# Another order for the steps of an attention loop and four routing units instead of three in the tail behind it

## The chip, the cores and the metric

The kernel runs on one core of a Trainium2 chip. The metric is the device time of one execution in microseconds (us), as the median over runs. A profile of one execution shows what each engine does: PE is TensorE (PEld its weight loads), DVE is VectorE, ACT is ScalarE, POOL is GpSimd, and SP is SyncE, which here issues most of the transfers.

## What is computed

A token attention, a channel attention and a mixture of eight experts follow one another on 8 batches of 256 tokens with 128 features. Cut to what matters:

```python
x = x + attn(layernorm(x))            # (8, 256, 128)
x = x + ffn(layernorm(x))

def token_diffusion(x):               # 16 heads of 8
    qk, v = x @ Wqk, x @ Wv
    logits = (2 * qk @ qk.T - q2[:, None] - q2[None, :]) / sqrt(8) * tau
    return softmax(logits) @ v @ Wo
def channel_diffusion(x):             # the same over channels: 8 groups of 16, qk and v transposed
    ...
def attn(x):
    x = x + token_diffusion(layernorm(x)) * gamma1
    return x + channel_diffusion(layernorm(x)) * gamma2
def ffn(t):                           # 2048 tokens, 8 experts, 512 hidden
    prob = softmax(t @ switch_w + switch_b)
    e = argmax(prob)
    return (gelu(t @ w1[e] + b1[e]) @ w2[e] + b2[e]) * max(prob)
```

## The kernel before

Every engine has its own program, written out by hand in the order in which it runs; semaphores join them. So an engine that waits holds up all that stands behind it.

**The loop.** `step(b, p)` runs for b = 0 to 7, one batch each. A step has eight logits groups (`logits(b, p, 0..7)` on TensorE, two heads each), eight exponentials (`exps`, ScalarE) and four groups that apply them to the values (`pv`, TensorE, into bank 4). The logits use two pairs of banks in turn, so `logits(b, p, j)` waits until exps j-2 has been read. Between these stand pieces of the neighbouring batches:

- for batch n = b+2: `normT` (TensorE turns the normalised tokens xh into bank aux[0]), `evac_hT` (ScalarE, into hT), `project_qv` (TensorE), `evac_qv` (ScalarE, into qs and vs), `squares` and `sum_pieces` (GpSimd), `pieces` (VectorE, splits keys and queries into bf16 parts in stackA and stackB). SP then transposes the two stacks by DMA (lines 362 and 367); the logits of step b+2 wait for both.
- for batch b+3: `normalise` (VectorE, writes xh).
- for batch m = b-1: `evac_pv` (ScalarE, into oT), `oT_back` (TensorE, into aux[1]), `divide` (VectorE: rden, then on), `onT_` (TensorE, into aux[0]), `evac_onT` (ScalarE), `project_o` (TensorE, the output projection, other half of aux[0]), `residual1` (VectorE, writes x1).

VectorE's order within a step is divide(b-1), pieces(b+2), normalise(b+3), residual1(b-1). TensorE's `normT(n)` waits for xh and for `x1_ready`, since `residual1` reads the bank that it shares with it. TensorE's order in a step is logits 0, 1, pv 3 of the batch before, logits 2, normT, logits 3, pv 0, project_qv, logits 4, oT_back, logits 5, pv 1, logits 6, 7, onT_, pv 2, project_o.

**The tail.** The channel attention and the router work on four units of two batches (four tiles of 128 tokens each). For each unit u TensorE runs `x2T` (turn), `project_c`, `gram_dots` and `gram_sums` (channel logits), `value_T`, `attn_wo`, `apply_c`, `rowsT` and `router`. VectorE runs `mask_and_max`, `over_sum`, `result` (the new x), `stats3` (statistics of the third layernorm). GpSimd runs `square_qc`, `both_inputs` and `rsqrt3`, ScalarE the copies `copy_...` between them, the exponentials `exp_c`, and `norm3`, which writes the normalised tokens. Then come the routes: `route` (logits of the experts), `exp_r`, `choose` (one-hot of the best), `probability`, the counts of earlier tokens by matmuls (`ranks_of_earlier`, `ranks`), and `place` (each token's row in its expert's region). There are three routes: unit 0, units 1 and 2 together, unit 3 (`ROUTES`, line 191).

GpSimd scatters the tokens, one indirect transfer for each of 16 tiles (`scatter`, line 519), into a table in memory. When all have landed, and zero rows (`pad_rows`, line 338, four transfers on SP and four on ScalarE) behind each expert's tokens too, 23 expert tiles are read back and worked off, two layers each.

The lines that set the order of GpSimd's work before the scatters are these:

```python
            rsqrt3(0)
            square_qc(3)
            rsqrt3(1)
            rsqrt3(2)

            pool.wait_ge(s("ids_ready"), 1)
            pool.wait_ge(s("prob_ready"), 1)
            pool.wait_ge(s("pos_ready"), 1)
            pool.wait_ge(s("tn_act"), 1)
            scatter(0, range(0, UT))
```

`keep_busy` issues matmuls whose results nobody reads, into bank 7.

## Time and profile before

| | us |
|---|---|
| median of 3 runs (lowest and highest) | 216.36 (216.25, 217.65) |
| the profiled execution | 215.49 |
| its span from first to last instruction | 213.7 |
| TensorE busy | 178.2 (83%) |
| ScalarE busy | 136.0 (64%) |
| VectorE busy | 133.5 (62%) |
| GpSimd busy | 98.3 (46%) |

The span has four stretches: the start to about 22 us, the eight attention steps to about 107, the tail with the channel attention, the routes and the scatters to about 163, and the expert tiles to the end. The busy shares are means over stretches with different limits; what an edit in one stretch is worth is read from that stretch. The granted clock of TensorE was 1.00 of its upper level, 2.4 GHz, in every stage from 32 to 165 us.

### The profile page before, as it was taken

Reading aid. Unit: us, or ns where it says so; the run is one execution under the profiler, and the core shown is the slowest. Engines: PE = TensorE matmul, PEld = TensorE weight load, DVE = VectorE, ACT = ScalarE, POOL = GpSimd, SP = SyncE. Lnnn points to the kernel's source line nnn. Section 1 sums busy time; section 2 is a strip of 40 time slices with the busy share of each in tenths; the row PEclk is TensorE's granted clock in tenths of the full one; section 3 lists DMA queues with packets and bytes.
Section 4 is the critical chain, followed back from the end, with each engine's and each line's share of the span. In section 5 each row is a group of like instructions: output and inputs, shape, how many; then the busy total and the mean of one; then the engine's idle time right before and its main releaser. Section 6 shows DMA issues by size and latency. Waiting matters only on the chain.

```text
span 213.7 us, 5335 instructions
## 1 busy us (share of the span) xinstructions
PE 178.2 (83%) x1749; PEld 132.7 (62%) x1749; DVE 133.5 (62%) x490; ACT 136.0 (64%) x237; POOL 98.3 (46%) x162
## 2 busy tenths in 40 slices
PE   0185787979898989898999997897896999999980
PEld 0054343434444444454689986797794999999970
DVE  3569977484747565958235889738702667667651
ACT  2124869898999989889746656513322677877740
POOL 6751518341514142645225344778820354445551
PEclk9999889999999999999999999999999999999996
DMA  4700095959495869698000000222834443333100
GB/s 102 196 0 2 0 175 107 240 98 198 93 205 98 201 83 214 95 235 270 0 3 2 0 3 0 74 102 87 263 79 123 113 110 101 88 108 92 37 8 0
DMA packets 45308, 21.40 MB, mean 100 GB/s; under 512 B 32077, under 2 KB 43344, under 8 KB 45281
## 3 DMA queue, kind: packets, MB, share of 16 engines
q1 hardware_dynamic: 42480, 17.23, 37.1%
q0 software_dynamic: 1504, 3.17, 4.7%
q10 hardware_dynamic: 1296, 0.67, 1.3%
q8 instruction: 14, 0.23, 0.4%
q14 instruction: 14, 0.11, 0.2%
HBM read 9.36 MB, written 4.81 MB: 66 GB/s over the span
## 4 chain that ended last, share of the span: by engine, by line
PE 46%; DVE 28%; POOL 9%; DMA 7%; issue 6%; ACT 1%; SPq 1%; POOLq 1%; DVEq 0%; ACTq 0%
PE psum L1540 9%; PE psum L1531 9%; PE psum L1247 7%; POOL slots L519 5%; PE psum L1234 3%; DMA arena<-stackA 3%; PE psum L1219 2%; PE psum L1257 2%; DVE x L845 2%; DVE xh L849 2%; DMA slots<-rec,pos 2%; DVE bn L823 2%; POOL rr L424 2%; DMA xin<-in_x 2%; PE psum L1298 1%
## 5 line engine op out<-in xcount | busy, mean ns | idle before, releaser
L602 ACT ACTIVATE arena<-psum 128x1024 f32<-128x1024 f32 x64 | 63.7, 1034 | 5.1 <-PE psum L1234 4.4
L579 POOL DMA_INDIRECT out<-arena x23 | 22.6, 983 | 31.3 <-DVE arena L1190 31.3
L1247 PE MATMUL psum<-arena,vaug 128*32 128x256 f32 x512 | 35.1, 393 | 0.2 <-ACT oT L618 0.2
L1234 PE MATMUL psum<-arena 64*128 64x256 bf16 x256 | 23.4, 274 | 2.9 <-ACT arena L602 2.2
L1540 PE MATMUL psum<-w2s,hj 128*128 x184 | 24.5, 276 | 1.0 <-ACT hj L762 1.0
L1179 DVE TENSOR_TENSOR hpre<-psum,b1j 128x512 f32<-128x512 f32 x23 | 15.9, 692 | 14.8 <-PE psum L1531 14.7
L1531 PE MATMUL psum<-tTj,w1j 128*128 128x128 f32 x184 | 24.3, 275 | 0.0
L1540 PEld LDWEIGHTS psum<-w2s,hj 128*128 128x128 f32 x184 | 22.4, 192 | 1.4 <-issue 1.4
L1531 PEld LDWEIGHTS psum<-tTj,w1j 128*128 128x128 f32 x184 | 22.3, 192 | 0.0
L762 ACT ACTIVATE hj<-hpre 128x512 f32<-128x512 f32 x23 | 14.5, 630 | 12.1 <-DVE hpre L1179 12.1
L1247 PEld LDWEIGHTS psum<-arena,vaug 128*32 128x32 f32 x512 | 13.6, 110 | 12.4 <-issue 6.5
L1367 PE MATMUL psum<-ident 128*128 128x128 f32 x152 | 19.1, 280 | 0.9 <-POOL tick L522 0.8
L1234 PEld LDWEIGHTS psum<-arena 64*128 64x128 bf16 x256 | 8.1, 94 | 18.1 <-ACT arena L602 9.5
L1367 PEld LDWEIGHTS psum<-ident 128*128 128x128 f32 x152 | 17.8, 192 | 1.5 <-POOL tick L522 1.2
L519 POOL DMA_INDIRECT slots<-rec,pos x16 | 16.8, 1049 | 3.9 <-issue 3.9
L1210 PE MATMUL psum<-ident,xh 128*128 128x128 f32 x16 | 3.8, 326 | 14.1 <-DVE xh L849 10.3
L909 DVE RECIPROCAL rden<-psum 128x32 f32<-128x32 f32 x8 | 2.8, 354 | 19.9 <-PE psum L1257 19.9
L769 ACT ACTIVATE w1j<-w1s 128x512 f32 x23 | 14.3, 628 | 0.9 <-issue 0.6
L484 POOL TENSOR_TENSOR sq<-qs 128x256 f32<-128x256 f32 x8 | 4.9, 612 | 21.4 <-ACT qs L595 21.4
L1219 PE MATMUL psum<-wqkv,hT 128*128 128x256 f32 x32 | 11.5, 494 | 1.6 <-ACT hT L612 1.6
L1186 DVE TENSOR_TENSOR zj<-psum,b2b 128x128 f32<-128x128 f32 x23 | 6.7, 290 | 8.9 <-PE psum L1540 8.9
L1210 PEld LDWEIGHTS psum<-ident,xh 128*128 128x128 f32 x16 | 2.0, 160 | 15.8 <-issue 9.5
(208 smaller groups left out, 349.5 us busy)
## 6 DMA issues: line engine op xcount, KB each, us to landing
arena<-slots SPq DMA_DIRECT2D x23, 129.0 KB, 2.1
w1s<-in_w SPq DMA_DIRECT2D x8, 256.0 KB, 3.5
w2s<-in_w SPq DMA_DIRECT2D x8, 256.0 KB, 3.4
xin<-in_x SPq DMA_DIRECT2D x1, 768.0 KB, 7.7
slots<-padrec SPq DMA_DIRECT2D x5, 129.0 KB, 3.6
slots<-padrec ACTq DMA_DIRECT2D x4, 129.0 KB, 3.6
b2b<-in_b SPq DMA_DIRECT2D x1, 512.0 KB, 5.8
out<-arena POOLq DMA_INDIRECT x23
```

Source lines behind the costliest of these rows:

```text
L519: pool.indirect_dma_start(slots[:, :], bass.IndirectOffsetOnAxis(ap=pos[:, k:k + 1], axis=0), rec[:, k, :], None).then_inc(s("sorted"), 16)
L579: pool.indirect_dma_start(out_rows, bass.IndirectOffsetOnAxis(ap=recj[:, j, IDENT:].bitcast(I32), axis=0), oj[:, j, :], None, bounds_check ...
L602: act.activation(expo[j % 4][:, :, :, :].rearrange("p t e n -> p t (e n)"), lg_view(j % 2), ACT.Exp).then_inc(s("exp_ready"), 1)
L762: act.activation(hj[k % 2][:, :, :], hpre[k % 2][:, :, :], ACT.Gelu_apprx_tanh)\
L769: act.activation(w1j[k][:, :], w1s[:, bass.ds(ex, 1), :].rearrange("p e f -> p (e f)"), ACT.Copy)\
L1179: dve.tensor_tensor(hpre[k % 2][:, :, :], banks[2 + k % 2][:, :].rearrange("p (f t) -> p f t", f=FT), at_j(b1j, j).unsqueeze(2) .broadcast ...
L1219: i = pe.matmul(bank[:, t * 2 * D:(t + 1) * 2 * D], hT[:, t * P:t * P + P], wqkv[:, :], start=True, stop=True)
L1234: i = pe.matmul(logit_banks[j % 2][e][:, t * N:t * N + N], keysT[p][rows, t, j, :], qrysT[p][rows, :, j, :], start=True, stop=True)
L1247: i = pe.matmul(pv_bank[32 * jj:32 * jj + 32, half * N:half * N + N], vaug[p][:, t, 4 * g + jj, :], expo[(2 * g + jj // 2) % 4][:, jj % 2, ...
L1367: pe.matmul(banks[7][:, 0:P], ident[:, :], ident[:, :], start=True, stop=True)
L1531: i = pe.matmul(banks[2 + k % 2][:, f * P:f * P + P], w1j[k][:, f * P:f * P + P], tTj[k % 2][:, :], start=True, stop=True)
L1540: i = pe.matmul(banks[4 + k % 2][:, 0:D], hj[k % 2][:, f, :], w2s[:, bass.ds(ex, 1), f, :].rearrange("p e d -> p (e d)"), start=(f == 0), ...
```

## The change

In the loop: the first logits of step b+1 are issued at the end of step b, ahead of the output projection; logits 4 go ahead of `project_qv`, and ScalarE's `evac_qv` behind exps 4; `onT_` goes ahead of logits 7. `normT` writes aux[1] instead of aux[0] and waits for `on_ready` instead of `x1_ready`; in return `oT_back`, which writes aux[1] too, waits until ScalarE has read hT.

In the tail: four routes, one for each unit, with a fourth bank for the ranks. The order of all four engines is written anew. On GpSimd, unit 0's first two scatters go ahead of `rsqrt3(2)`, the other two behind it; unit 1's four go ahead of `rsqrt3(3)`. On VectorE, unit 0 is placed ahead of `stats3(2)`; on ScalarE, `norm3(0)` and `norm3(1)` stand together behind `copy_qc(3)`. The matmuls of `keep_busy` write another bank.

The diff, with lines that only follow from these left out:

```diff
@@ -188,8 +188,8 @@
         sqc = [early[:, 1, :]] + [expo_all[:, u * UX:u * UX + UX] for u in range(1, UNITS)]
         unit_bank = [banks[7], banks[0], banks[1], banks[2]]
         value_bank = [banks[7], banks[3], banks[3], banks[3]]
-        ROUTES = ((0, UT), (UT, 3 * UT), (3 * UT, TILES))
-        rank_bank = [banks[4], banks[5], banks[6]]
+        ROUTES = tuple((UT * u, UT * u + UT) for u in range(UNITS))
+        rank_bank = [banks[4], banks[5], banks[6], banks[7]]
...
@@ -544,29 +544,30 @@
             square_qc(1)
             both_inputs(6)
             square_qc(2)
-            both_inputs(7)
             rsqrt2(2, 3 * UT, TILES)
             rsqrt3(0)
+            rsqrt3(1)
+            both_inputs(7)
             square_qc(3)
-            rsqrt3(1)
+
+            pool.wait_ge(s("ids_ready"), 1)
+
+            def unit_placed(u):
+
+                pool.wait_ge(s("prob_ready"), u + 1)
+                pool.wait_ge(s("pos_ready"), u + 1)
+                pool.wait_ge(s("tn_act"), u + 1)
+
+            unit_placed(0)
+            scatter(0, range(0, 2))
             rsqrt3(2)
-
-            pool.wait_ge(s("ids_ready"), 1)
-            pool.wait_ge(s("prob_ready"), 1)
-            pool.wait_ge(s("pos_ready"), 1)
-            pool.wait_ge(s("tn_act"), 1)
-            scatter(0, range(0, UT))
-            pool.wait_ge(s("prob_ready"), 2)
-            pool.wait_ge(s("pos_ready"), 2)
-            pool.wait_ge(s("tn_act"), 2)
-            scatter(1, range(UT, 2 * UT - 1))
+            scatter(0, range(2, UT))
+            unit_placed(1)
+            scatter(1, range(UT, 2 * UT))
             rsqrt3(3)
-            scatter(1, range(2 * UT - 1, 2 * UT))
-            pool.wait_ge(s("tn_act"), 3)
+            unit_placed(2)
             scatter(2, range(2 * UT, 3 * UT))
-            pool.wait_ge(s("prob_ready"), 3)
-            pool.wait_ge(s("pos_ready"), 3)
-            pool.wait_ge(s("tn_act"), 4)
+            unit_placed(3)
             scatter(3, range(3 * UT, TILES))
...
@@ -609,7 +610,7 @@
 
                 act.wait_ge(s("xT_ready"), n + 1)
                 ge(act, s("qv_ready"), n)
-                act.activation(hT[:, :], aux[0][:, 0:N], ACT.Identity, bias=cols[:, 1:2], scale=cols[:, 0:1])\
+                act.activation(hT[:, :], aux[1][:, 0:N], ACT.Identity, bias=cols[:, 1:2], scale=cols[:, 0:1])\
                    .then_inc(s("hT_ready"), 1)
 
...
@@ -683,11 +684,11 @@
                 if has_second(b):
                     evac_hT(b + 2)
                 exps(b, 3)
-                if has_second(b):
-                    evac_qv(b + 2)
                 if b == B - 1:
                     copy_h2T(0)
                 exps(b, 4)
+                if has_second(b):
+                    evac_qv(b + 2)
                 exps(b, 5)
...
@@ -717,35 +718,36 @@
 
             copy_vT(0)
             copy_h2T(1)
+            copy_h2T(2)
             evac_pv(B - 1)
             copy_qc(1)
-            copy_h2T(2)
+            copy_qc(2)
             exp_c(0)
-            copy_vT(1)
             evac_onT(B - 1)
-            copy_qc(2)
             copy_wp(0)
             exp_c(1)
-            copy_vT(2)
+            exp_c(2)
+            copy_vT(1)
+            copy_wp(1)
             norm2_last()
             copy_yT(0)
-            exp_c(2)
-            copy_wp(1)
+            copy_vT(2)
+            copy_wp(2)
             copy_h2T(3)
+            exp_r(0)
+            copy_yT(1)
+            copy_qc(3)
             norm3(0)
-            copy_wp(2)
-            exp_r(0)
-            copy_qc(3)
-            copy_yT(1)
+            norm3(1)
+            copy_yT(2)
+            exp_r(1)
+            exp_c(3)
+            exp_r(2)
             copy_vT(3)
-            copy_yT(2)
-            norm3(1)
-            exp_c(3)
-            exp_r(1)
+            copy_wp(3)
             norm3(2)
-            copy_wp(3)
             copy_yT(3)
-            exp_r(2)
+            exp_r(3)
             norm3(3)
             pad_rows(act, E // 2, E)
...
@@ -1063,14 +1065,8 @@
                 k, n = slice(a, b_), b_ - a
                 dve.wait_ge(s("rl_ready"), b_ // UT)
                 dve.wait_ge(s("scale3_ready"), b_ // UT)
-                if n == UT:
-                    link(dve.tensor_tensor(rl[:, k, :], unit_bank[a // UT][:, :].rearrange("p (t d) -> p t d", d=D)[:, :, 0:E],
-                                           over_e(rr[:, 1, k], n), ALU.mult))
-                else:
-                    link(dve.tensor_tensor(rl[:, k, :].rearrange("p (u t) e -> p u t e", t=UT),
-                                           psum[:, 0:2, :].rearrange("p u (t d) -> p u t d", d=D)[:, :, :, 0:E],
-                                           rr[:, 1, k].rearrange("p (u t) -> p u t", t=UT).unsqueeze(3)
-                                           .broadcast_to([P, 2, UT, E]), ALU.mult))
+                link(dve.tensor_tensor(rl[:, k, :], unit_bank[g][:, :].rearrange("p (t d) -> p t d", d=D)[:, :, 0:E],
+                                       over_e(rr[:, 1, k], n), ALU.mult))
...
@@ -1113,37 +1109,41 @@
             residual1(m)
             stats1(m)
             variance(0, mvB, 3 * UT, TILES)
+            mask_and_max(2)
             over_sum(1)
             result(0)
             shift_of(0, mvB, TILES - T, TILES, 3)
             norm2(3, range(3 * UT, TILES - T))
-            mask_and_max(2)
+            over_sum(2)
             stats3(0)
-            over_sum(2)
+            result(1)
+            stats3(1)
             shift3(0)
             route(0)
-            result(1)
-            stats3(1)
+            shift3(1)
             choose(0)
+            result(2)
             probability(0)
-            result(2)
             place(0)
-            shift3(1)
             stats3(2)
+            route(1)
             mask_and_max(3)
+            choose(1)
+            route(2)
+            over_sum(3)
+            place(1)
+            probability(1)
+            choose(2)
+            probability(2)
             shift3(2)
-            route(1)
-            over_sum(3)
-            choose(1)
-            probability(1)
-            place(1)
+            place(2)
             result(3)
             stats3(3)
-            route(2)
+            route(3)
             shift3(3)
-            choose(2)
-            probability(2)
-            place(2)
+            choose(3)
+            probability(3)
+            place(3)
...
@@ -1205,9 +1205,11 @@
         def _(pe):
             def normT(n):
                 pe.wait_ge(s("xn_ready"), n + 1)
-                ge(pe, s("x1_ready"), n - 3)
+                ge(pe, s("on_ready"), n - 3)
+                if n == 2:
+                    pe.wait_ge(s("turned_act"), 2)
                 for t in range(T):
-                    i = pe.transpose(aux[0][:, t * P:t * P + P], xh[:, t, :], ident[:, :])
+                    i = pe.transpose(aux[1][:, t * P:t * P + P], xh[:, t, :], ident[:, :])
                 i.then_inc(s("xT_ready"), 1)
...
@@ -1252,6 +1254,8 @@
             def oT_back(m):
                 pe.wait_ge(s("o_read"), m + 1)
                 ge(pe, s("on_ready"), m)
+                if m + 3 < B:
+                    pe.wait_ge(s("hT_ready"), m + 4)
                 for t in range(T):
                     for half in range(2):
                         i = pe.transpose(aux[1][:, (t * 2 + half) * P:(t * 2 + half) * P + P],
...
@@ -1405,7 +1409,8 @@
             def step(b, p):
                 nxt, last = has_next(b), has_last(b)
                 m, n = b - 1, b + 1
-                logits(b, p, 0)
+                if b == 0:
+                    logits(b, p, 0)
                 logits(b, p, 1)
                 if last:
                     pv(m, 1 - p, 3)
@@ -1416,11 +1421,11 @@
                     x2T(0)
                 logits(b, p, 3)
                 pv(b, p, 0)
+                logits(b, p, 4)
                 if has_second(b):
                     project_qv(b + 2)
                 if b == B - 2:
                     turn_channel_weights()
-                logits(b, p, 4)
                 if last:
                     oT_back(m)
                 logits(b, p, 5)
@@ -1428,10 +1433,12 @@
                     project_c(0)
                 pv(b, p, 1)
                 logits(b, p, 6)
-                logits(b, p, 7)
                 if last:
                     onT_(m)
+                logits(b, p, 7)
                 pv(b, p, 2)
+                if nxt:
+                    logits(b + 1, 1 - p, 0)
                 if b == B - 1:
                     value_T(0)
                 if last:
...
@@ -1466,53 +1473,56 @@
 
             pe.wait_ge(s("exp_ready"), B * 8 - 1)
             x2T(1)
+            x2T(2)
+            gram_dots(0)
             pv(B - 1, 1, 3)
-            gram_dots(0)
             project_c(1)
             gram_sums(0)
+            project_c(2)
             oT_back(B - 1)
-            x2T(2)
+            gram_dots(1)
+            gram_sums(1)
+            onT_(B - 1)
+            gram_dots(2)
+            project_o(B - 1)
+            attn_wo(0)
+            gram_sums(2)
+            apply_c(0)
             pe.wait_ge(s("exp_ready"), B * 8)
             value_T(1)
-            gram_dots(1)
-            onT_(B - 1)
-            project_c(2)
-            gram_sums(1)
-            attn_wo(0)
-            project_o(B - 1)
-            gram_dots(2)
-            apply_c(0)
+            attn_wo(1)
             value_T(2)
-            gram_sums(2)
             rowsT(0)
-            attn_wo(1)
-            x2T(3)
-            router(0)
             apply_c(1)
             attn_wo(2)
+            router(0)
+            x2T(3)
+            apply_c(2)
+            rowsT(1)
             project_c(3)
-            value_T(3)
-            apply_c(2)
+            router(1)
             ranks_of_earlier(0)
-            gram_dots(3)
-            rowsT(1)
             ranks(0)
             rowsT(2)
+            gram_dots(3)
             gram_sums(3)
-            router(1)
             router(2)
+            value_T(3)
             ranks_of_earlier(1)
+            ranks(1)
             keep_busy(4)
             attn_wo(3)
-            ranks(1)
+            ranks_of_earlier(2)
+            keep_busy(3)
             apply_c(3)
-            ranks_of_earlier(2)
+            ranks(2)
+            ranks_of_earlier(3)
             keep_busy(3)
             rowsT(3)
             keep_busy(2)
             router(3)
             keep_busy(14)
-            ranks(2)
+            ranks(3)
```

## Rows read from the trace of the kernel before

**Rows 1.** Busy time by stage: PE, PEld, DVE, ACT, POOL, clock, DMA share, GB/s

```profile
104.00:116.00 12.00, 11.89 (x112) 10.01 (x109) 3.40 (x12) 8.23 (x16) 4.23 (x6) 1.00 0.01 2
```

**Rows 2.** Chain that ended last, attention steps: start us, length us, what

```profile
47.35 0.41 PE psum L1210 x2
...
72.05 0.37 DVE rden L909
...
77.67 0.62 DVE xh L849 x2
```

**Rows 3.** Timeline of one step: start, length, engine, line, operation, [idle before <-releaser]

```profile
76.45 1.94 ACT L602 ACTIVATE arena<-psum 128x1024 f32<-128x1024 f32 x2 [0.54 <-PE psum L1234]
...
78.21 0.41 DVE L919 TENSOR_TENSOR x<-psum,x 128x256 f32<-128x256 f32 x1
...
78.77 0.41 PE L1210 MATMUL psum<-ident,xh 128*128 128x128 f32 x2 [0.81 <-DVE x L919]
...
79.36 1.87 SPq L367 DMA_TRANSPOSE arena<-stackB  x1
...
81.61 0.38 ACT L595 ACTIVATE qs<-psum 128x256 f32<-128x256 f32 x1 [0.45 <-PE psum L1219]
...
82.52 0.36 DVE L909 RECIPROCAL rden<-psum 128x32 f32<-128x32 f32 x1 [3.89 <-PE psum L1257]
...
83.31 0.41 DVE L873 TENSOR_TENSOR pf<-qs,s2b 128x256 f32<-128x256 f32 x1
...
86.49 0.61 PE L1234 MATMUL psum<-arena 64*128 64x256 bf16 x8
```

**Rows 4.** Chain that ended last, behind the loop and behind the scatters

```profile
95.78 0.44 DVE x L919
...
117.06 0.89 PE psum L1323 x8
...
155.33 3.40 DMA slots<-rec,pos
```

**Rows 5.** Transposes of the queries, line 367, seven of them: issue to landing

```profile
DMA to landing us min/median/max: 4.3/4.8/5.4
```

**Rows 6.** Timelines of TensorE, VectorE and ScalarE in the tail

```profile
122.82 1.16 PE L1347 MATMUL psum<-wp,arena 128*128 128x128 f32 x8
...
124.25 0.19 DVE L1067 TENSOR_TENSOR rl<-psum,rr 128x32 f32<-128x32 f32 x1
...
125.03 0.68 DVE L1043 TENSOR_TENSOR rec<-psum,xin 128x512 f32<-128x512 f32 x1
...
125.15 1.03 PE L1309 MATMUL psum<-arena,wvc 128*128 128x256 f32 x4
...
126.30 0.58 ACT L648 ACTIVATE arena<-psum 128x512 f32<-128x512 f32 x1
...
127.14 0.88 DVE L832 TENSOR_SCALAR ve<-mv 128x4 f32<-128x4 f32 x1
...
130.99 0.17 DVE L1106 CAST pos<-first 128x4 int32<-128x4 f32 x1
...
132.53 0.17 DVE L832 TENSOR_SCALAR ve<-mv 128x4 f32<-128x4 f32 x1
```

**Rows 7.** Timeline of GpSimd up to the first scatter

```profile
126.96 1.04 POOL L512 TENSOR_TENSOR arena<-arena 128x512 f32<-128x512 f32 x1 [2.82 <-ACT arena L648]
128.07 0.73 POOL L514 TENSOR_TENSOR arena<-arena 128x256 f32<-128x256 f32 x1
...
132.77 1.01 POOL L501 TENSOR_TENSOR rr<-ve,nhalf 128x4 f32<-128x4 f32 x1 [3.00 <-DVE ve L832]
133.97 1.21 POOL L519 DMA_INDIRECT slots<-rec,pos  x1 [0.19 <-issue]
```

**Rows 8.** Zero rows behind the experts' tokens, SP's transfers, line 338

```profile
L338 SPq DMA_DIRECT2D slots<-padrec x4: 333/342/365, 149.1 to 153.5; - x4
...
DMA to landing us min/median/max: 2.6/3.8/4.5
```

More of the change, by code:

```diff
@@ L1366, in keep_busy @@
                 for _ in range(n):
-                    pe.matmul(banks[7][:, 0:P], ident[:, :], ident[:, :], start=True, stop=True)
+                    pe.matmul(rank_bank[0][:, 0:P], ident[:, :], ident[:, :], start=True, stop=True)
             def tiles_oh(u, v):
@@ L1379, in ranks_of_earlier @@
                     pe.wait_ge(s("x1_ready"), B)
-                else:
+                elif g == 2:
                     pe.wait_ge(s("on_ready"), B)
@@ L1398, in ranks @@
                               skip_group_check=True)
-                if g == 2:
+                if g == UNITS - 1:
                     for k in range(TILES):
```

## Prediction

> **What bounds the kernel now.** I read the busy time by stage first, then the chain that ended last, then the timelines of the stretches that the change touches. The chain runs through three stretches. From 31 to 79 us it turns round one loop for each step of the attention; from 95 to 126 it is nearly all TensorE, which is full there (11.89 us busy of the 12 from 104 to 116 [rows 1]); from 134 to 159 GpSimd's scatters follow one another, and the expert tiles stand behind them.
>
> In the attention steps the ring is made of VectorE and TensorE. VectorE's divide (rden) starts at 72.05, its xh is done at 77.67 + 0.62 = 78.29 [rows 2], TensorE's normT starts at 78.77 and the next rden at 82.52 [rows 3]: one turn is 10.47 us. An earlier normT started at 47.35 [rows 2], three turns before 78.77, so the turn is steady. [rows 3] also show who is idle in it. TensorE stands 0.81 us before normT and waits for x1, the residual (78.21 + 0.41 = 78.62). ScalarE stands 0.54 us before the step's first exps and 0.45 us before qs. VectorE stands 3.89 us before rden, until oT_back has ended. So ScalarE's two holes are not what closes the ring: it has 0.99 us of slack in each turn. The ring is rden to xh or x1 on VectorE, then normT to oT_back on TensorE.
>
> **The change in the steps.** Three things move. (a) logits(b+1, 0) goes ahead of project_o: the first exps then no longer wait behind it, which fills ScalarE's 0.54 us. (b) logits 4 goes ahead of project_qv, and evac_qv behind exps 4, which fills the 0.45 us. (c) normT writes the bank aux[1] and waits for `on_ready` instead of `x1_ready`. Only (c) shortens the ring: normT now waits for xh at 78.29, not for x1 at 78.62, so each turn loses 0.33 us. Between normT and oT_back stand the same groups as before (logits 3, pv 0, project_qv, logits 4, in another order), so that arc keeps its length. VectorE's arc also keeps it: qs comes later by one exps less the 0.45 us that it used to wait, some 0.6 us, and GpSimd's squares of it with it, but VectorE reads qs at 83.31 only, behind rden and divide, while qs ended at 81.99 [rows 3]; 82.6 is still ahead of that. The new turn is 10.47 - 0.33 = 10.14 us. The ring first closes on normT of the fourth batch counted from 0, so normT gains four times 0.33 = 1.32 us by step 5. In steps 6 and 7 there is no normT; logits(7, 0) ahead of project_o(5) and TensorE's missing wait there are worth about 0.16 more by my count of its groups, an estimate. x1 of batch 5, at 95.78 [rows 4], then comes at 94.3. The tail starts **1.48 us** earlier.
>
> Bounds: below, 0, if xh itself slips by what x1 no longer costs; above, all of TensorE's 0.81 us four times plus 0.16, 3.4 us, if VectorE's arc shrank too. I take 1.48, because the rows give VectorE no idle time within its arc.
>
> oT_back gets a wait for hT. It costs nothing: project_qv, ahead of it on TensorE, already waits for the same hT. The wait of logits(b+1, 0) for the transposed queries now stands ahead of project_o on TensorE. The queries were issued at 79.36 [rows 3] and land 4.8 us later, 5.4 at most [rows 5], so by 84.8; the logits that need them start at 86.49 [rows 3]. On the new turn this comes about 1 us nearer (0.33 for the turn, 0.65 for project_o), so 0.7 us or more of cover is left. I cost it at 0.
>
> **The tail up to the first scatter.** Before, unit 0's positions were ready at 130.99 + 0.17 = 131.16 [rows 6], but GpSimd stood in `rsqrt3(2)` until 132.77 + 1.01 = 133.78, waiting for unit 2's statistics; the first scatter went at 133.97 [rows 7]. In the new order nothing of unit 2's statistics is ahead of it. What is ahead: `rsqrt3(1)`, `both_inputs(7)`, `square_qc(3)`, and unit 0's own place.
>
> The GpSimd side: `square_qc(3)` needs project_c(3), whose last slot ended at 125.15 [rows 6]. The new order has the same groups ahead of it and also apply_c(2), eight matmuls at 0.89 [rows 4], and rowsT(1), half of that; so 1.33 later, and some 0.3 for two short waits that I count on the way (attn_wo(1) for VectorE, value_T(2) for ScalarE's copy). Less 1.48: 125.3. The pipeline's end and copy_qc(3) (0.58 [rows 6]) give 126.1, the squares (1.04 and 0.73 [rows 7]) 128.0.
>
> The VectorE side: apply_c(1) started at 122.82 [rows 6] and takes 1.0 with its start; it now has x2T(3) and router(0), 1.33 together, behind it instead of ahead. Less 1.48, with 0.4 for waits, it ends at 121.4. result(1) and stats3(1) take 127.14 - 125.03 + 0.2 = 2.3 [rows 6]: 123.7. Small VectorE operations cost 0.22 from start to start (0.19 for the first of route [rows 6], plus the hop). shift and route are five (1.0), ScalarE's exponential about 0.3, choose five (1.1): one-hot at 126.1. result(2) 0.7, probability and place six operations (1.3): 128.1. ScalarE's norm3(0) ends earlier.
>
> Both sides meet at 128.0 to 128.1. They also disturb each other. When `square_qc(3)` ran before (126.96 to 128.80 [rows 7]), VectorE's ve took 0.88 us and ended with the first half, where it elsewhere takes 0.17 [rows 6]. In the new order probability and place of unit 0 lie beside these squares, so I add 0.2: positions at 128.2, **first scatter at 128.4, 5.6 us earlier**. Bounds of the disturbance: 0, and 0.7 (0.88 less 0.17).
>
> The Trainium skill (SBUF — State Buffer, Who interferes with whom) has this as an exclusive lock on the port pair that VectorE and GpSimd share: whoever issues first holds it for its whole instruction. By that rule every two-input VectorE operation that starts beside the squares would wait for their end, and the first scatter would come at 128.6 instead of 128.4; the trace agrees with its one clear case, the 0.88.
>
> **The scatters and behind.** The sixteen went from 133.97 to 155.33, 21.36 us, with one rsqrt among them. Now there are two: plus 1.0 [rows 7]. The mean from start to start is (21.36 - 1.0)/15 = 1.36. Unit 1 must be placed when GpSimd has done four scatters and the rsqrt: 128.4 + 5.4 + 1.0 = 134.8. VectorE gets there in turn: stats3(2) 1.6, route(1) 0.9, mask_and_max(3) 0.9, choose(1) 1.1, route(2) 0.9, over_sum(3) 0.6, place(1) and probability(1) 1.3, so 7.3 from the end of place(0) less an overlap of 0.4: 135.0. A stall of 0.2. Units 2 and 3 have a spare us or more by the same count: GpSimd reaches them near 141 and 146, their places are done near 138 and 144.5. Last scatter: 128.4 + 21.36 + 1.0 + 0.2 = **151.0, 4.3 us earlier** than 155.33.
>
> What is late next is the padding. The counts come with the last place, three us earlier by the same count. Its last transfer on SP was issued at 153.5 and took 2.6 to 4.5 us to land, 3.8 in the middle [rows 8], so 157.3 before, against 155.33 + 3.40 = 158.73 for the last scatter [rows 4]. Three us earlier it is 154.3, against 154.4; with a slow landing 155.0. I add 0.2. The expert tiles keep their length. **Sum: -4.1 us.** The profiled execution took 215.49, which makes 211.4; the median of the runs shown is 216.36, which makes **212.3**.
>
> **Rivals.**
> 1. *The ring opens altogether* (0.10): VectorE's arc shortens with (a) and (b), and TensorE's whole 0.81 us goes. That is 0.48 more in each of four turns, 1.9: 210.4. For it: both holes of ScalarE are filled. Against: no row shows VectorE waiting within its arc.
> 2. *The scatters starve* (0.18): the first goes at 128.4, but units 1 to 3 come as late as VectorE lets them, since four routes cost seven small operations more than three, and each norm3 stands ahead of an exponential on ScalarE. If the run stretches by 2.1 us, 214.4. For it: the margin at unit 1 is already -0.2. Against: units 2 and 3 have spare time.
> 3. *The new order does nothing* (0.07): the units' places end where they did, and the loop's 0.33 is lost: 216.4.
> 4. *Slower, by one mechanism* (0.07): logits(b+1, 0) stands waiting for the transposed queries with project_o, pv 3 and normT queued behind it, and the ring closes through the DMA. It takes landings of more than 4.8 + 0.7 us; each us beyond adds one in each of five steps. With 1.3 us beyond (landings of 6.8 us) that is 6.5 less the 4.1: 218.8, slower by over 1%. Against it: the longest of seven took 5.4.
>
> **How the numbers follow.** The forecast has 0.58, and its own range is 211 to 213.7 (scatter bounds 0 and 0.7, padding 0 and 0.6, ring 0 to 3.4 with the middle likeliest). The range goes from 209.8 (rival 1 without the disturbance, the stall at unit 1 and the padding, 0.2 each) to 214.6 (rival 2 with the padding) and leaves out rivals 3 and 4. About 1% is what a measurement of this kernel can tell from no change, so faster is below 214.2: the forecast, rival 1, and half of rival 2, 0.77. Within 1%: the other half and rival 3, 0.16. Slower: rival 4, 0.07.
>
> **What would show it.** In the changed profile: normT waits for xh, not x, and the turn is 10.1 us; ScalarE's idle time before the first exps and qs is gone or has moved to exps 5 and 6; the first scatter is near 128.4 and follows `square_qc(3)` or place(0); the last starts near 151.0; the first load of slots is released by the scatter or, barely, by the padding. Wrong would be: a turn of 9.6 or of 10.4, a scatter that waits over a us for a unit, a fall of the granted clock below 1.00 between 116 and 150, or TensorE waiting for a transpose.

## The result, and the profile of the changed kernel

The changed kernel took 214.62 us (median of 4 runs, 214.28 to 214.73); the kernel before, run beside it, 216.94 (216.25 to 217.65). The ratio is 0.989, with an interval of 0.9847 to 0.9933: faster by about 1%. The prediction was 212.3 with a range of 209.8 to 214.6. The direction was right; of the 4.1 us that the sum promised, 2.3 came, and the time lies at the range's upper edge, 0.02 us beyond it. One run of e1 below, 216.86 us against 213.25 to 214.28 in its other three, counts as slow: its ratio leaves that run out.

The profiled execution took 214.28 us, with a span of 212.5. The table cuts the span at five events. The column "again" is a second profile of the unchanged kernel, taken later for a reason told below.

| distance in us | before | before, again | after | change predicted |
|---|---|---|---|---|
| start to normT of batch 3, counted from 0 | 36.42 | 36.43 | 36.85 | 0 |
| to x2T(1), the start of the tail | 70.64 | 70.62 | 68.09 | -1.48 |
| to the start of the last scatter | 48.27 | 48.29 | 46.74 | -2.85 |
| to TensorE's first token turn of the expert tiles | 6.42 | 6.82 | 7.68 | +0.2 |
| to the end | 51.95 | 53.14 | 53.14 | 0 |
| span | 213.7 | 215.3 | 212.5 | -4.1 |

The loop gave more than predicted, the tail's order about half, and two stretches behind the last scatter gave some of it back. The misses cancel in part: the loop's 1.07 us beyond the sum stand against 3.57 short of it in the three rows below, so that the time came so near the range is luck as far as the loop goes. Where this normT starts varies by itself: in the profiles of this study it lies between 36.03 and 36.85, with the loop's order old or new. The two rows of x2T(1), before and after, and TensorE's first token turn in the changed kernel:

```profile
107.06 0.60 PE L1292 MATMUL psum<-ident,tn 128*128 128x128 f32 x4
```

```profile
104.94 1.04 PE L1296 MATMUL psum<-ident,tn 128*128 128x128 f32 x8
...
159.36 0.30 PE L1534 MATMUL psum<-ident,arena 128*128 128x128 f32 x1 [2.27 <-DMA arena<-slots]
```

The timeline of TensorE in the changed kernel (start, length, engine, line, operation; in brackets the idle time before it and what ended it), where [rows 3] had normT waiting 0.81 us for x:

```profile
67.09 0.44 PE L1212 MATMUL psum<-ident,xh 128*128 128x128 f32 x2 [0.39 <-DVE xh L851]
...
69.10 1.13 PE L1221 MATMUL psum<-wqkv,hT 128*128 128x256 f32 x4
...
70.07 0.60 PE L1261 MATMUL psum<-ident,oT 128*128 128x128 f32 x4
...
77.02 0.44 PE L1212 MATMUL psum<-ident,xh 128*128 128x128 f32 x2 [0.39 <-DVE xh L851]
```

normT waits for xh now, and the turn is 77.02 - 67.09 = 9.93 us, against 10.47. ScalarE's timeline no longer shows the holes before the first exps and before qs [rows 3]; a hole of 0.30 stands before exps 6. hT is done at 67.84 + 0.57 = 68.41:

```profile
67.84 0.57 ACT L613 ACTIVATE hT<-psum,cols 128x256 f32<-128x256 f32 x1
...
72.36 1.02 ACT L603 ACTIVATE arena<-psum 128x1024 f32<-128x1024 f32 x1 [0.30 <-PE psum L1236]
```

GpSimd's timeline in the changed kernel, up to the fifth scatter, beside [rows 7]:

```profile
112.16 1.04 POOL L512 TENSOR_TENSOR arena<-arena 128x512 f32<-128x512 f32 x1
...
124.29 0.72 POOL L507 TENSOR_TENSOR xin<-x,xin 128x256 f32<-128x256 f32 x1
125.55 1.04 POOL L512 TENSOR_TENSOR arena<-arena 128x512 f32<-128x512 f32 x1 [0.53 <-ACT arena L649]
126.67 0.73 POOL L514 TENSOR_TENSOR arena<-arena 128x256 f32<-128x256 f32 x1
129.28 1.20 POOL L519 DMA_INDIRECT slots<-rec,pos  x1 [1.89 <-ACT rec L627]
...
135.63 0.96 POOL L519 DMA_INDIRECT slots<-rec,pos  x1 [0.31 <-DVE rec L1092]
```

VectorE's timeline over the same stretch, beside [rows 6]:

```profile
112.37 1.10 DVE L1036 TENSOR_TENSOR atn<-at,rsum 128x256 f32<-128x256 f32 x1
...
124.35 0.68 DVE L841 SCALAR_TENSOR_TENSOR shift<-mv,rr 128x4 f32<-128x4 f32 x1 [0.28 <-POOL rr L501]
...
125.83 0.80 DVE L1084 TENSOR_TENSOR oh<-first,minus 128x32 bf16<-128x32 f32 x1
...
128.09 0.17 DVE L1102 CAST pos<-first 128x4 int32<-128x4 f32 x1
```

The first scatter no longer follows unit 2's statistics: it starts at 129.28 instead of 133.97 [rows 7]. The three slow VectorE operations are read against GpSimd below.

The end of the chain of waits in the changed kernel, where [rows 4] had a landing of 3.40 us:

```profile
151.68 4.74 DMA slots<-rec,pos
```

And SP's paddings there, beside [rows 8]:

```profile
L338 SPq DMA_DIRECT2D slots<-padrec x4: 332/342/365, 146.7 to 151.1; - x4
...
DMA to landing us min/median/max: 2.7/4.5/5.1
```

TensorE's busy time by stretch in the changed kernel (busy, matmuls, granted clock as a share of 2.4 GHz, DMA share, GB/s):

```profile
150.00:152.00 2.00, 1.77 (x16) 1.00 1.03 199
152.00:154.00 2.00, 2.00 (x19) 1.00 1.09 181
...
160.00:162.00 2.00, 1.46 (x7) 0.61 0.48 113
162.00:164.00 2.00, 2.00 (x12) 0.53 0.44 103
```

TensorE waits 2.27 us for its first token turn (the row at 159.36 above), and the first expert tiles then run at close to 1.2 GHz, the lower level.

### The profile page after: what moved, and what is told of

Same layout as the page of the kernel before. It is cut to its first block and busy times, and to the rows that moved or that the text cites. A ratio compares the mean times of both kernels' runs of the same rounds, so it can differ in the third digit from the quotient of the medians.

```text
span 212.5 us, 5385 instructions
## 1 busy us (share of the span) xinstructions
PE 180.9 (85%) x1764; PEld 134.9 (63%) x1764; DVE 136.2 (64%) x505; ACT 137.2 (65%) x238; POOL 98.4 (46%) x162
## 5 line engine op out<-in xcount | busy, mean ns | idle before, releaser
L1236 PE MATMUL psum<-arena 64*128 64x256 bf16 x256 | 25.9, 286 | 1.4 <-ACT arena L603 1.2
L1541 PE MATMUL psum<-tTj,w1j 128*128 128x128 f32 x184 | 25.7, 286 | 0.0
L1541 PEld LDWEIGHTS psum<-tTj,w1j 128*128 128x128 f32 x184 | 23.9, 203 | 0.0
L1550 PEld LDWEIGHTS psum<-w2s,hj 128*128 128x128 f32 x184 | 22.4, 192 | 1.0 <-issue 1.0
```

The source lines that it names most:

```text
L1236: i = pe.matmul(logit_banks[j % 2][e][:, t * N:t * N + N], keysT[p][rows, t, j, :], qrysT[p][rows, :, j, :], start=True, stop=True)
L1541: i = pe.matmul(banks[2 + k % 2][:, f * P:f * P + P], w1j[k][:, f * P:f * P + P], tTj[k % 2][:, :], start=True, stop=True)
L1550: i = pe.matmul(banks[4 + k % 2][:, 0:D], hj[k % 2][:, f, :], w2s[:, bass.ds(ex, 1), f, :].rearrange("p e d -> p (e d)"), start=(f == 0), ...
```

## The experiments

**Which part pays.** The loop part on the old tail, and the new tail on the old loop.

```diff
 # e1: before, and of the change only the steps' order and normT's bank
 # e2: the changed kernel with these edits undone
```

> The kernel before with the loop's part of the change alone (first logits ahead, fifth ahead of q and v, normT in aux[1]); the tail keeps its old order. Theory A (the loop pays, and the new tail order gives back most of what it wins between the last scatter and the first expert tiles): normT every 9.93 us, tail start 2.1 us earlier, all of it kept to the end because the old tail follows TensorE, so the span is about 211.6 and the ratio 0.990. Rival B (the gain comes from the tail's order): under 0.7 us, ratio 0.997 or more.

> The changed kernel with the loop as it was before; only the tail has its new order and four routes. Theory A: the first scatter at 131.4, the last start at 153.8, that is 1.5 us earlier than before, but a landing of 4.7 us instead of 3.4 and 1.2 us for slow matmuls in the first expert tile eat it: span 214.7, ratio 1.003 to 1.006. Rival B: the tail's order keeps what it wins, ratio 0.993 or less.

The loop alone took 214.10 us (213.25 to 216.86), ratio 0.9855 (0.9806 to 0.9905); the tail alone 216.74, 1.0003 (0.9979 to 1.0027). So the measured gain is the loop's. The ends of their chains of waits, e1 first:

```profile
152.73 4.34 DMA slots<-rec,pos
```

```profile
153.84 4.44 DMA slots<-rec,pos
```

x2T(1) starts at 104.44 in e1 and at 107.14 in e2. So the last scatter starts 48.29 us behind it with the old tail and 46.70 with the new one: the new order does win 1.6 us there, yet nothing of it reaches the end.

**The loop: one edit or two.** e6 is the changed kernel without (c), e7 the kernel before with (c) alone.

```diff
 # e7
-                ge(pe, s("x1_ready"), n - 3)
+                ge(pe, s("on_ready"), n - 3)
...
-                    i = pe.transpose(aux[0][:, t * P:t * P + P], xh[:, t, :], ident[:, :])
+                    i = pe.transpose(aux[1][:, t * P:t * P + P], xh[:, t, :], ident[:, :])
```

> The changed kernel without part (c): normT writes its old bank again and waits for x1; the order of logits 0, 4 and of evac_qv stays changed. By the prediction only (c) shortens the ring: the turn goes back to 10.47 and the time rises by about 2.2 us from the changed kernel's 214.6, to 216.8. Rival: the two moved logits give part of the 0.54 us a turn, the part that the wait for x1 does not explain (0.21); then the turn is 10.2 to 10.3 and the time 215.5 to 216.

> The kernel before with part (c) alone: normT writes the other bank and waits for on_ready, and oT_back for hT; all orders stay. By the prediction the turn is 10.14 (10.47 less the 0.33 of x1). If (c) carries the whole measured gain it is 9.93. If (c) needs (a) and (b), 10.3 or more, because the moved waits come back at another place.

One run each: 216.28 and 216.33 us, which can't be told from the kernel before (215.86 to 217.46 beside them); the turns can. TensorE's timeline of e6, and behind it that of e7:

```profile
67.97 0.41 PE L1210 MATMUL psum<-ident,xh 128*128 128x128 f32 x2 [0.82 <-DVE x L921]
...
78.30 0.41 PE L1210 MATMUL psum<-ident,xh 128*128 128x128 f32 x2 [0.81 <-DVE x L921]
```

```profile
67.68 0.44 PE L1212 MATMUL psum<-ident,xh 128*128 128x128 f32 x2 [0.40 <-DVE xh L849]
...
69.63 1.13 PE L1221 MATMUL psum<-wqkv,hT 128*128 128x256 f32 x4 [0.18 <-ACT hT L612]
...
71.01 0.66 PE L1261 MATMUL psum<-ident,oT 128*128 128x128 f32 x4
...
78.01 0.44 PE L1212 MATMUL psum<-ident,xh 128*128 128x128 f32 x2 [0.39 <-DVE xh L849]
```

Both turns are 10.33 us: each part alone gives 0.14, together 0.54. e7 shows why. TensorE's and ScalarE's rows of the kernel before, one turn ahead of [rows 3], so with normT at 78.77 - 10.47 = 68.30:

```profile
69.97 1.13 PE L1219 MATMUL psum<-wqkv,hT 128*128 128x256 f32 x4
...
71.35 0.66 PE L1257 MATMUL psum<-ident,oT 128*128 128x128 f32 x4
```

```profile
69.18 0.59 ACT L612 ACTIVATE hT<-psum,cols 128x256 f32<-128x256 f32 x1
```

In e7 it takes 78.01 - 71.01 = 7.00 us from oT_back to the next normT, 0.42 less than before (78.77 - 71.35): that is (c) in full. But from normT to oT_back it takes 3.33 instead of 3.05, because project_qv now waits for hT. ScalarE's timeline of e7:

```profile
65.78 1.94 ACT L602 ACTIVATE arena<-psum 128x1024 f32<-128x1024 f32 x2 [0.53 <-PE psum L1236]
...
68.99 0.59 ACT L612 ACTIVATE hT<-psum,cols 128x256 f32<-128x256 f32 x1
```

hT stands behind exps that still start late, after the 0.53 us hole that waits for logits 0 behind project_o. So hT is done 1.90 us behind normT in e7, where project_qv could have started at 1.67, its place before. In the changed kernel hT is done at 1.32, since part (a) closes that hole, and project_qv starts at 2.01, since part (b) puts logits 4 ahead of it; from normT to oT_back it takes 2.98. By these numbers (a) or (b) alone would keep the wait away; no run has one without the other. The changed turn is short because (c) removes one wait and the new order the wait that would take its place.

**Up to the first scatter.** Positions are written at 128.26 (128.09 + 0.17), the first scatter starts 1.02 us later. e4 puts a one-element memset on GpSimd behind each of unit_placed's three waits; e13 (built on e9, below) one memset behind all three; e12 (on e9 too) sets unit 2's statistics ahead of unit 0's placing again.

```diff
 # e4, in unit_placed
+                pool.memset(mark[:, 3 * u:3 * u + 1], 0.0)         # behind prob_ready
...
+                pool.memset(mark[:, 3 * u + 1:3 * u + 2], 0.0)     # behind pos_ready
...
+                pool.memset(mark[:, 3 * u + 2:3 * u + 3], 0.0)     # behind tn_act
 # e12
+            rsqrt3(2)
             unit_placed(0)
-            scatter(0, range(0, 2))
-            rsqrt3(2)
-            scatter(0, range(2, UT))
+            scatter(0, range(0, UT))
```

> The changed kernel with three memsets of one column on GpSimd in each unit's place, one behind each of the three waits ahead of its scatters, as marks in the trace. In the changed kernel unit 0's positions were written at 128.26 and its first scatter began only at 129.28. Theory D (the first indirect transfer of the program has a start-up of its own of about 0.7 us that shows where GpSimd is not busy just before): the third mark stands at about 128.4 and the scatter 0.9 behind it. Rival E (the wait for ScalarE's normalised rows is what ends late): the third mark stands at 129.1, 0.2 ahead of the scatter.

> The changed kernel with halved paddings (211.33) and one memset of 128 x 1 between unit 0's three waits and its first scatter. In the changed kernel the first scatter starts 1.02 us after the positions are written, in the kernel with a memset behind each wait 0.49. If the delay belongs to a scatter that is the first instruction after a long wait, whatever the waits are, the first scatter starts 0.45 to 0.5 after the positions, everything behind it 0.5 earlier, 210.7 to 210.9. If it belongs to the three waits in a row, nothing moves: 211.3 within 0.15.

GpSimd's timeline of e4 from its second mark on, and behind it that of e13:

```profile
128.06 0.10 POOL L561 MEMSET mark<- 128x1 f32 x1 [0.36 <-DVE pos L1106]
128.09 0.10 POOL L563 MEMSET mark<- 128x1 f32 x1
128.49 1.20 POOL L520 DMA_INDIRECT slots<-rec,pos  x1 [0.30 <-issue]
```

```profile
128.40 0.10 POOL L569 MEMSET mark<- 128x1 f32 x1 [1.10 <-DVE pos L1110]
129.23 1.20 POOL L525 DMA_INDIRECT slots<-rec,pos  x1 [0.74 <-issue]
```

e4's third mark follows the second at once, so the wait for norm3's tokens holds nothing up, whatever the releaser in the row at 129.28 says. There the scatter starts 0.30 us behind the last mark, so a start-up of its own of some 0.7 us is out too. In e13 positions are ready at 128.17, the memset starts 0.23 later and the scatter 0.74 behind it: the delay is there again. Some 0.5 us of it comes when GpSimd has stood through all the waits without an instruction between; what it is stays open. e4 took 214.28 us in its one run; e13 took 212.03 (ratio 0.9765, 0.9725 to 0.9805), no gain on e9.

> The changed kernel with halved paddings (211.33), and unit 2's statistics ahead of unit 0's placing on GpSimd again; the four routes stay. The statistics' variance ends near 129.3 there, so the rsqrt runs to 130.4 and the first scatter goes at 130.6 instead of 128.9; the run of sixteen is shorter by the one rsqrt and its start, 1.05 + 0.2. The last scatter is then 0.4 to 0.5 later and the time 211.7 to 211.9. If the placing ahead of the statistics is what the new order is worth, 212.8. If the position of one rsqrt does not matter, 211.3 within 0.15.

GpSimd's timeline of e12:

```profile
131.06 1.21 POOL L524 DMA_INDIRECT slots<-rec,pos  x1 [0.20 <-issue]
```

From x2T(1) the last scatter starts at 47.58 us in e12, 46.73 in e9, and 48.27 in the kernel before: of the tail's 1.5 us some 0.85 is the placing ahead of the statistics, and 0.7 the routes and the rest of the order. e12 took 213.47 (0.9816, 0.9768 to 0.9864), more than expected; its profile has a granted clock of 0.50 from 160 to 162 us, at the first expert tiles, where e9 below has 1.00, so its time holds more than the later scatters.

**Behind the last scatter.** First the unchanged kernel once more.

> The kernel before, profiled once more and nothing changed: how far the start (first normT at 36.42) and the landing of the last scatter (3.40) move by themselves. If the start's spread of 36.0 to 36.9 over the profiles so far is chance, normT starts anywhere in that range here, and the distance from the first to the fifth normT stays 42.35 within 0.05. Theory L1, the landing is a matter of the order: 3.4 within 0.2 again. Theory L2, it is a matter of chance and 3.40 was a lucky one: 4.2 to 4.8, as in the other kernels so far.

Its chain of waits, its TensorE timeline, and its stretches:

```profile
155.34 3.96 DMA slots<-rec,pos
```

```profile
162.16 0.30 PE L1524 MATMUL psum<-ident,arena 128*128 128x128 f32 x1 [1.41 <-DMA arena<-slots]
...
163.47 1.89 PE L1531 MATMUL psum<-tTj,w1j 128*128 128x128 f32 x8
```

```profile
164.00:168.00 4.00, 4.00 (x25) 0.64 0.42 109
```

The kernel before has the low clock at the expert tiles too, in this execution; the one shown first had not. Its first groups take 1.89 us here and 1.06 there, and the stretch to the end 53.14 and 51.95. So the 1.19 us at the end of the table need no new cause. Whether the change makes the low clock likelier isn't shown: with whole paddings and 18 of `keep_busy`'s matmuls behind the scatters TensorE's pause before its first token turn was 2.03 to 2.27 us in the four profiles with the new order, all of them low behind it, and 1.01, 1.41, 1.43 and 1.86 with the old one, low in the second and third. Against this profile the change loses only 0.86 us behind the last scatter. The landing with the old order was 3.40 and 3.96 here, 4.34 in e1, 3.91 in e7; with the new order 4.74, 4.44 (e2), 4.92 (e3), 4.50 (e4), 5.50 (e6). The means are 3.90 and 4.82, and the two sets do not overlap, though only by 0.10, so the longer landing belongs to the order and not to chance alone. A ground for it stands in SP's rows: with the new order the first padding is issued 5.0 us before the last scatter (146.7 and 151.68), before it was 6.3 (149.06 and 155.33), so more of the paddings' traffic falls on the last scatters. In e6 it is issued 3.8 us before (149.17 and 152.97), and there the landing is the longest, 5.50.

e3 fills TensorE's pause; e9 halves the paddings' bytes: the record's halves change places, and the half that a padding need not carry is zeroed before the attention, in 512 rows for each expert, enough for the counts of these inputs.

```diff
 # e3
             pe.wait_ge(s("scattered"), 8)
-            keep_busy(18)
+            keep_busy(32)
 # e9
-                eng.dma_start(slots[bass.ds(row, P), :], padrec[:, :]).then_inc(s("padded"), 16)
+                eng.dma_start(slots[bass.ds(row, P), D:REC], padrec[:, D:REC]).then_inc(s("padded"), 16)
...
+            for e in range(E):
+                sp.dma_start(slots[e * REGION:e * REGION + 4 * P, 0:D].rearrange("(t p) d -> p t d", p=P),
+                             padrec[:, 0:D].unsqueeze(1).broadcast_to([P, 4, D])).then_inc(s("zeroed"), 16)
```

> The changed kernel with 32 instead of 18 unread matmuls behind the last scatter's tick, so that TensorE has work until the first rows are there. Theory A (the 2.27 us without work in front of the first tile let the granted clock fall, and its first two layer-1 groups took 1.92 and 1.61 us instead of 1.06): the clock stays at its upper level, first layer-2 group 1.2 us earlier, ratio to before 0.983. Rival C (the slow groups wait for something else, such as the weights' copy, or the unread matmuls delay the first tile): ratio 0.989 as it was, or worse.

> The changed kernel with half as many bytes in the eight paddings: the record's halves change places, so that a padding has to write only the normalised half and the token number, and the first 512 rows of each expert's other half are zeroed once before the attention starts, where the DMA engines carried nothing (enough rows for these inputs). Theory P: the last scatter lands in 4.74 us instead of 3.40 because the paddings' 8 x 129 KB share the DMA engines with it (their mean busy share is about 1 from 149 to 153). Then half the bytes bring the landing to 3.4 to 4.0, the first load 0.7 to 1.3 earlier, and with the shorter pause of TensorE the clock falls less: 212.3 to 213.8. Theory Q: the number of packets sets it, which stays (1024 rows of padding), or the scatters' own packets: landing 4.4 to 5.0, time 214.3 to 214.9. Theory R: the paddings were hidden all along and the zeroing delays the first transposes: 215 or more.

e3: 213.03 us, ratio 0.9827 (0.9794 to 0.9859). Its first expert groups run at full speed, in TensorE's timeline and its stretch:

```profile
159.99 1.08 PE L1541 MATMUL psum<-tTj,w1j 128*128 128x128 f32 x8
```

```profile
160.00:162.00 2.00, 2.00 (x18) 1.00 0.42 128
```

e9: 211.33 us (211.31 to 211.48), ratio 0.9771 (0.9733 to 0.9809), the lowest time of the study. Its chain of waits, its TensorE timeline, and its stretches:

```profile
151.24 3.45 DMA slots<-rec,pos
```

```profile
157.57 0.30 PE L1540 MATMUL psum<-ident,arena 128*128 128x128 f32 x1 [0.92 <-DMA arena<-slots]
...
158.85 1.06 PE L1547 MATMUL psum<-tTj,w1j 128*128 128x128 f32 x8
```

```profile
150.00:152.00 2.00, 1.80 (x17) 1.00 0.53 169
152.00:154.00 2.00, 2.00 (x19) 1.00 0.26 78
```

The DMA engines' share from 150 to 154 falls from 1.03 and 1.09 to 0.53 and 0.26, and the landing from 4.74 to 3.45. The paddings and the last scatters share the DMA engines, and it is the paddings' bytes that count here, since the number of their rows stays. TensorE's pause shrinks with it, to 0.92 us, and in this profile the clock stays up.

> The loop part of the change on the old tail, with the halved paddings: the changed kernel with halved paddings (211.33) less its new tail order. In the profiles with whole paddings the last scatter of the old tail started at 152.73 and that of the new one, with halved paddings, at 151.24, with the first normT at 36.36 and 36.41. Theory T1: the new order's 1.5 us was real and only lost in the paddings' traffic behind it; with the traffic halved it shows, and this kernel takes 212.6 to 213.0. Theory T2: the new order is worth nothing at the end whatever the paddings do: 211.1 to 211.6.

e11 took 212.88 (0.9823, 0.9782 to 0.9864), inside the band expected if the new order's gain is real. The end of its chain of waits:

```profile
152.65 3.32 DMA slots<-rec,pos
```

The last scatter starts 1.4 us later than in e9 and lands as fast. The new order with halved paddings, e9 and e13, has ratios of 0.9771 and 0.9765. The intervals overlap, so half a per cent for the tail's order is likely and not shown; what the traces show is the earlier last scatter.

> The changed kernel with halved paddings and 26 instead of 18 filler matmuls behind the last scatter, 0.9 us more of them, to where the first tokens came in (157.57). If the spread of the kernels with halved paddings (211.3 to 211.5 in one set of runs, 211.6 to 213.1 with a memset more in another) comes from TensorE's pause and the clock behind it, the first expert groups take 1.06 us in this profile, the highest of its times lies within 0.6 us of the lowest, and the ratio to the kernel before is 0.970 to 0.977. If the pause has nothing to do with the spread, it stays 1.5 us wide and the ratio at 0.977 or above.

e14 (e9 with 26 filler matmuls) took 211.68 (0.9792, 0.9735 to 0.985), with one run at 214.5: no gain on e9. Its profile has the groups at 1.06 to 1.13 us, but the spread that was to vanish did not. The pause's length alone does not tell whether the clock falls, though it goes with it: all three profiles with a pause of 0.92 to 1.01 us (before, e9, e11) have the full clock behind it, and eight of the nine with 1.33 to 2.27 the low one. e13 paused 1.33 us before its first token turn and ran its first groups in 1.38 and 1.91 us, e1 paused 1.86 and ran them in 1.06.

## Why the prediction came out as it did

**The ring.** That normT would wait for xh, and that x1 was what closed the ring, was right; the term was mis-sized, -0.33 a turn against -0.54, and to the start of the tail -1.48 against -2.55 (2.18 of it by normT of batch 7, and 0.37 in steps 6 and 7, where the estimate had 0.16). The step that failed is "Only (c) shortens the ring", with its ground that ScalarE has 0.99 us of slack in each turn. Slack belongs to each handover, not to the turn: before, hT was done at 69.77 and project_qv started at 69.97, so at that place it was 0.2. (c) alone uses it up (e7), and the new order gives it back. The missing 0.21 us is made of 0.09 between xh and normT (0.15 behind x1 before, 0.06 behind xh now), 0.07 from normT to oT_back, and 0.06 from oT_back, which takes 0.60 instead of 0.66. Rival 1 came halfway: of TensorE's 0.81 us before normT 0.39 is left.

**The first scatter.** Predicted 128.4, measured 129.28, and that with a tail that began 0.64 us earlier than predicted; counted from x2T(1) it is 24.34 us against 22.82. GpSimd's side came as summed: its squares ended at 127.40, 22.46 us behind x2T(1), against 22.4. VectorE's positions came 0.70 late, about half of the 1.5 us. The term that was mis-sized is the disturbance, taken at 0.2. In the changed kernel shift took 0.68 us instead of 0.16 and ended with `both_inputs` (125.03 and 125.01); the one-hot took 0.80 instead of 0.19 and ended with the squares (126.63 and 126.59). From 124.35 to 128.26 no row shows VectorE idle, so these two put 0.52 + 0.61 = 1.13 us straight into the positions. That is beyond the upper bound of 0.7, which counted one meeting. The rest of VectorE's sum was some 0.2 too long, and GpSimd was busy until 127.40 itself, so at most 0.86 of the 1.13 reached the first scatter. A third operation, atn, took 1.10 us where the other three take 0.42, and ended at 113.47, just behind GpSimd's squares (113.20); VectorE waits in between, so what of it reached the positions isn't shown.

The prediction called ve its "one clear case". The trace of the kernel before has a second, beside the squares' other half (128.07 to 128.80 [rows 7]), where the usual is 0.19:

```profile
128.14 0.71 DVE L1084 TENSOR_TENSOR cand<-re,rmx 128x32 f32<-128x32 f32 x1
```

All this fits the lock in the Trainium skill (SBUF — State Buffer, Who interferes with whom), whose 128.6 in the prediction was nearer than 128.4. But ve has one input, so it was no case of the two-input rule that the prediction took from there, and not every two-input operation waits. Beside the rsqrt, in GpSimd's and VectorE's rows of the changed kernel, the one-hot of the next unit takes its usual 0.19:

```profile
131.76 1.06 POOL L501 TENSOR_TENSOR rr<-ve,nhalf 128x4 f32<-128x4 f32 x1
```

```profile
132.17 0.19 DVE L1084 TENSOR_TENSOR oh<-first,minus 128x32 bf16<-128x32 f32 x1
```

By a lock held for the whole instruction it would have ended at 132.82; here the measurement decides. No run moved the squares away to test the three meetings. The other half of the 1.5 us is the start of the first scatter, 1.02 us behind the positions where the sum had 0.2; e4 and e13 bound it without naming it.

**The run of scatters** was right: 151.68 - 129.28 = 22.40 us, predicted 22.6 with its stall of 0.2 at unit 1, which is 0.01 (0.31 against the usual 0.30). Rival 2 is out.

**The paddings** are the step that cost the most behind the scatters. The sum set them as a race, last padding against last scatter, and added 0.2. Both are transfers on the same DMA engines: with the scatters pushed into the paddings' time the last scatter itself lands later, by 0.9 us on the means, and TensorE's first token turn comes 0.86 us later behind it than in the second profile of the kernel before; with half the bytes it lands in 3.45 (e9).

**The expert tiles** "keep their length": so they do, against a profile of the kernel before with the same low clock (53.14 and 53.14). The sum counted from an execution with a full clock (51.95), and "keep their length" leaves the clock out; whether the new order made the low clock likelier stays open.

**Rivals 3 and 4.** The new tail gives nothing at the end by e2, but not for rival 3's reason: unit 0 is placed 0.8 us and the last scatter starts 1.5 us earlier from x2T(1). Rival 4 did not happen: from 37 to 104 us no row shows TensorE waiting for a transpose.

## What to carry to other kernels

Before a wait is taken out of a loop, list for each handover of the ring by how much the next input is early; the smallest margin, not an engine's idle time in the turn, bounds what the edit is worth, and a second edit may be needed to keep it. Work that ends together at a barrier and moves through the same DMA engines is not a race of two ends: add the bytes, and look at the engines' share in that stretch. Take the length of a stretch from more than one profile where the granted clock may differ.

## What the runs showed of the hardware

- A VectorE operation with two inputs that began beside a GpSimd operation on 128x256 or 128x512 elements ended 0.02 to 0.3 us behind that one's end in the three cases above, over four times its usual length for the small ones (0.68 and 0.80 against 0.16 and 0.19). Beside GpSimd's rsqrt on 128x4, which took 1.06 us, the same operation kept its 0.19.
- With whole paddings the last indirect scatter landed in 3.40 to 4.34 us where the first padding was issued 6.3 us before it, in 4.44 to 4.92 where that was 5.0, and in 5.50 where it was 3.8; with half the paddings' bytes in 3.3 to 3.75.
- Behind TensorE's pause before the expert tiles the granted clock fell to 0.5 to 0.6 of 2.4 GHz in the changed kernel and to 0.64 in one of two profiles of the kernel before; with the pause filled (e3) it stayed at 1.00, worth 1.6 us (214.62 to 213.03).
- GpSimd started the same first scatter 0.49 us (e4) or 1.0 us (the others with the new order, but for e12, where the rsqrt stands between) behind the positions, by whether an instruction stood between its waits; the cause is open.
